# Last destination block of the first gather among the mixer's pieces, and expert rows fetched and stored per block from a slot table

## The diff under test

The fifth group of the first hop's parts is issued with the other four, and so TensorE and VectorE take it in among the mixer's pieces as well, three parts at a step. The loads of the second layer's weights move into the first of the two hops after it. The node rows are written in order to DRAM (`token_rows`) batch by batch during the second of these hops. In place of the 50 scatters, VectorE compares each slot number with 128 places and 64 blocks, and 50 matmuls turn that into a table of 128 x 64 that names the node of each slot. GpSimd gathers each block's 128 rows by one column of the table and, six blocks later, scatters the block's 128 results to their place in node order (`expert_results`), with one count column behind; the remaining 64 count columns follow the last block. SyncE reads the results back in plain order for the combine. The zeroing of the slot rows is gone.

```diff
--- before.py
+++ after.py
@@ -25,6 +25,7 @@
 STRIP = NT * TP
 CELLS = NT * P * STRIP
 SPILL = 8 + WC * P
+LAG = 6
 PARTS = NB * NT
 PSLOT = 3
 EARLY_C = 18
@@ -157,6 +158,10 @@
         gate = sb("gate", [TP, 2, NT])
         pos = sb("pos", [TP, 2, NT], I32)
         block_e = sb("block_e", [P, MB], I32)
+        token_of = sb("token_of", [P, MB], I32)
+        result_of = sb("result_of", [P, MB], I32)
+        tok_id = sb("tok_id", [TP, NT])
+        no_token = sb("no_token", [P, MB])
         route = sb("route", [P, 12, 8])
         b2x = pT[:, :, :, :].rearrange("p k s c -> p (k s c)")[:, 0:2 * D].rearrange("p (s f) -> p s f", s=2)
         b2b = batch["b"][:, 0:BS * D].rearrange("p (s f) -> p s f", s=BS)
@@ -188,6 +193,8 @@
         def part(k):
             return hid[:, 8 * BT * TP + k * BT * TP:8 * BT * TP + (k + 1) * BT * TP]
         cs = [scratch(400 * k, 1, 400, TP) for k in range(10)]
+        at_place = [big[0:TP, at_acc + j * NT * P:at_acc + (j + 1) * NT * P].rearrange("p (t q) -> p t q", t=NT) for j in range(2)]
+        at_block = [hid[0:TP, j * NT * MB:(j + 1) * NT * MB].rearrange("p (t b) -> p t b", t=NT) for j in range(2)]
         small = scratch(4096, 12, E0).rearrange("p (k e) -> p k e", k=12)
 
         PS = ctx.enter_context(nc.psum_tensor("PS", [P, 8 * 512], F32))
@@ -224,8 +231,8 @@
         Ac = dram("count_cells", [CELLS + SPILL, 1])
         Zd = dram("zero_strip", [P, STRIP])
         Kd = dram("keys", [NW, P, WC])
-        Xs = dram("slot_rows", [MB * P, D])
-        Ys = dram("slot_results", [MB * P, D])
+        Xd = dram("token_rows", [N, D])
+        Yd = dram("expert_results", [2 * N + MB * P, D])
         strip_of = {n: t[0:CELLS, :].rearrange("(m p x) o -> m p (x o)", m=NT, p=P) for n, t in (("w", Aw), ("c", Ac))}
 
         def over(r, n):
@@ -240,7 +247,7 @@
             return t[:, i * BT:(i + 1) * BT, :]
 
         FN = {"L0": 8, "L1": 2}
-        NCONST = 11
+        NCONST = 13
         HOP_IN = {0: H, 1: ACC, 2: H, 3: ACC, 4: H}
         PIECES = [(x, w, w >= 2 and (x == "A" or w % 2 == 0)) for w in range(NW) for x in "AB"]
         UNITS = 3
@@ -281,6 +288,18 @@
                 window_keys(w)
                 sp.dma_start(strip_of["c"][w - 2], Zd).then_inc(S("zero_c"), 16)
             sp.dma_start(strip_of["c"][NW - 2], Zd).then_inc(S("zero_c"), 16)
+
+            def token_rows_out(i):
+                rows_of = Xd.rearrange("(t p) f -> p t f", p=TP)
+                sp.wait_ge(S("normed"), NB + i + 1)
+                for lo, hi in ((0, 112), (112, TP)):
+                    sp.dma_start(rows_of[lo:hi, i * BT:(i + 1) * BT, :], XN[lo:hi, i * BT:(i + 1) * BT, :]).then_inc(S("tokens_out"), 16)
+
+            def second_layer_weights():
+                load_mats("L1", [m for m in MATS if m.startswith("L1") and m != "L1_wr"])
+                sp.dma_start(w2_0[:, :, :].rearrange("p a b -> p (a b)")[:, 0:len(gnn1) * D],
+                             a["L1_rows"][0:len(gnn1) * D].partition_broadcast(P)).then_inc(S("L1_weights"), 16)
+                sp.dma_start(cols[:, :], a["L1_cols"]).then_inc(S("L1_weights"), 16)
 
             def parts(g):
                 if g < NB - 1:
@@ -297,6 +316,10 @@
             def chunks(h):
                 cells = strip_of["w" if h < 3 else "c"]
                 for m in range(NT):
+                    if h == 1 and m == 3:
+                        second_layer_weights()
+                    if h == 2 and m > BT and m % BT == 2:
+                        token_rows_out(m // BT - 1)
                     for c, (lo, hi) in enumerate(CHUNKS):
                         n = ((h - 1) * NT + m) * NC3 + c
                         if n == 3:
@@ -310,29 +333,31 @@
             sp.wait_ge(S("pair_sums"), NW)
             for g in range(NB - 1):
                 parts(g)
+            parts(NB - 1)
             sp.wait_ge(S("m2_out"), NB)
-            load_mats("L1", [m for m in MATS if m.startswith("L1") and m != "L1_wr"])
-            sp.dma_start(w2_0[:, :, :].rearrange("p a b -> p (a b)")[:, 0:len(gnn1) * D],
-                         a["L1_rows"][0:len(gnn1) * D].partition_broadcast(P)).then_inc(S("L1_weights"), 16)
-            sp.dma_start(cols[:, :], a["L1_cols"]).then_inc(S("L1_weights"), 16)
-            parts(NB - 1)
             for h in range(1, 3):
                 chunks(h)
 
 
-            zero_rows = Xs.rearrange("(p k r) f -> p k (r f)", p=P, k=16)
-            sp.dma_start(zero_rows, Zd[:, 0:1024].unsqueeze(1).broadcast_to([P, 16, 1024])).then_inc(S("slots_clear"), 16)
-            after(sp, "slots_filled", 16 * 2 * NT)
+            token_rows_out(NB - 1)
+            sp.wait_ge(S("slot_tables"), 1)
             with sp.Fori(0, MB // BS) as i:
                 for s in range(BS):
                     after(sp, f"block_y{s}", i + 1)
                     b = i * BS + s
-                    sp.dma_start(xblk(s), Xs[bass.ds(b * P, P), :]).then_inc(S(f"block_in{s}"), 16)
                     e = sp.value_load(block_e[0:1, bass.ds(b, 1)], min_val=0, max_val=E0 - 1)
                     sp.dma_start(wexp[:, s, :], a["L0_experts"][bass.ds(e, 1), :, :].rearrange("a p f -> (a p) f")).then_inc(S(f"expert_in{s}"), 16)
                     sp.dma_start(b2b[:, s, :], a["L0_b2"][bass.ds(e, 1), :].rearrange("a f -> (a f)").partition_broadcast(P)).then_inc(S(f"expert_in{s}"), 16)
 
 
+            for s in range(BS):
+                sp.wait_ge(S(f"block_stored{s}"), 16 * (MB // BS))
+            for i in range(NB):
+                for j in range(2):
+                    res = Yd[j * N:(j + 1) * N, :].rearrange("(t p) f -> p t f", p=TP)
+                    for lo, hi in ((0, 112), (112, TP)):
+                        sp.dma_start((H if j == 0 else ACC)[lo:hi, i * BT:(i + 1) * BT, 0:D],
+                                     res[lo:hi, i * BT:(i + 1) * BT, :]).then_inc(S(f"expert_rows{i}"), 16)
             sp.wait_ge(S("L0_ffn_out"), NB)
             load_mats("L1b", ["L1_wr"])
             sp.dma_start(row_store[:, 0:total["L1"] - len(gnn1) * D],
@@ -365,7 +390,9 @@
             g.iota(iota_j[:, :], [[1, P]], base=0, channel_multiplier=0, allow_small_or_imprecise_dtypes=True).then_inc(S("constants"), 1)
             g.iota(own[:, :], [[1, WC]], base=-int(BIG), channel_multiplier=WC, allow_small_or_imprecise_dtypes=True).then_inc(S("constants"), 1)
             g.iota(own_j[:, :], [[1, WC]], base=-int(BIG), channel_multiplier=0, allow_small_or_imprecise_dtypes=True).then_inc(S("constants"), 1)
-            pool.wait_ge(S("constants"), 7)
+            g.iota(tok_id[:, :], [[TP, NT]], base=1, channel_multiplier=1, allow_small_or_imprecise_dtypes=True).then_inc(S("constants"), 1)
+            g.iota(no_token[:, :], [[P, MB]], base=2 * N + 1, channel_multiplier=1, allow_small_or_imprecise_dtypes=True).then_inc(S("constants"), 1)
+            pool.wait_ge(S("constants"), 9)
             g.affine_select(out=ident[:, :], in_=ident[:, :], compare_op=ALU.not_equal, fill=1.0, base=0,
                             pattern=[[-1, P]], channel_multiplier=1).then_inc(S("constants"), 2)
 
@@ -398,30 +425,23 @@
                 cell_column(Ac, cnt, "cells_c", j)
 
 
-            pool.wait_ge(S("slots_clear"), 16)
+            def gather_block(b):
+                if b >= BS:
+                    pool.wait_ge(S("slots_tr"), b - BS + 1)
+                g.indirect_dma_start(xblk(b % BS), None, Xd, bass.IndirectOffsetOnAxis(ap=token_of[:, b:b + 1], axis=0)).then_inc(S(f"block_in{b % BS}"), 16)
+
+            pool.wait_ge(S("tokens_out"), 16 * 2 * NB)
             pool.wait_ge(S("slot_tables"), 1)
-            for j in range(2):
-                for t in range(NT):
-                    g.indirect_dma_start(Xs, bass.IndirectOffsetOnAxis(ap=pos[:, j, t:t + 1], axis=0),
-                                         XN[:, t, :], None).then_inc(S("slots_filled"), 16)
-
-
-            for s in range(BS):
-                pool.dma_start(Ys[s * P:(s + 1) * P, :], yblk(s)).then_inc(S(f"block_stored{s}"), 16)
-            late = iter(range(EARLY_C * WC, CH))
-            for b in range(MB):
-                pool.wait_ge(S(f"block_y{b % BS}"), b // BS + 2)
-                pool.dma_start(Ys[b * P:(b + 1) * P, :], yblk(b % BS)).then_inc(S(f"block_stored{b % BS}"), 16)
-                for _ in range(2):
-                    j = next(late, None)
-                    if j is not None:
-                        cell_column(Ac, cnt, "cells_c", j)
-            for s in range(BS):
-                pool.wait_ge(S(f"block_stored{s}"), 16 * (MB // BS + 1))
-            for t in range(NT):
-                for j in range(2):
-                    g.indirect_dma_start((H if j == 0 else ACC)[:, t, 0:D], None, Ys,
-                                         bass.IndirectOffsetOnAxis(ap=pos[:, j, t:t + 1], axis=0)).then_inc(S(f"expert_rows{t // BT}"), 16)
+            for b in range(MB + LAG):
+                if b < MB:
+                    gather_block(b)
+                if b >= LAG:
```

(52 more changed lines are left out.)

## What the kernel has to compute

```python
# N = 3125 nodes, D = 256, 53125 edges (25000 random ones, their reverses, 3125 loops)
xn = _layernorm(x)
# L0 graph part: three hops of a weighted sum over edges
support = xn @ weight; output = support
for _ in range(3):
    support = segment_sum(edge_weight[:, None] * support[dst], src); output = output + support
x = x + (output + bias) + L0_mix(xn)          # L0_mix: linear attention, LN, FF 1024, LN
# L0 experts: 16 experts of 256 -> 512 -> 256, the best two for each node
t = _layernorm(x)
topk_vals, topk_idx = top_k(t @ gate_w + gate_b, 2); topk_w = softmax(topk_vals)
h = relu(einsum('bsh,ehf->bsef', t, w1) + b1)
expert_out = einsum('bsef,efh->bseh', h, w2) + b2
sel = take_along_axis(expert_out, topk_idx[..., None], axis=2)
x = x + layernorm(t + sum(topk_w[..., None] * sel, axis=2)) * gamma + beta
# L1: two graph layers on neighbour means (edge counts), a mixer and two experts shared by all nodes
xn = _layernorm(x)
x = x + L1_gnn(xn) + L1_mix(xn)
x = x + L1_ffn(_layernorm(x))
```

## Where the time went without the edit

| what | value |
|---|---|
| the profiled execution's own time, its span | 3361.32 us, 3359.5 us |
| TensorE matmul busy, share of the span | 2648.7 us, 79% |
| GpSimd busy, share of the span | 1512.6 us, 45% |
| part matmuls, 125 x 256, four-byte floats (L781) | 1250 records; 30 of them (three parts) take 6.49 us |
| chunk reads of the two hops end, last hop's last matmul group starts | group at 1659.39 us, 21.69 us long |
| scatters of rows to slots (L405) | 50, 1180 ns each, the first at 1716.46 us |
| issue time between two of these GpSimd instructions | 0.30 us |
| VectorE operation on 125 x 400 (L1291) | 575 ns |
| TensorE, 128 x 128 weights against 32 columns (L743) | 32 records in 7.00 us |
| the page's chain, largest lines | L809 27%, L781 8%, L654 8%, L642 6%, DMA hid<-slot_rows 4% |
| 1850 to 2100 us: DMA engines' share, rate | 0.95 to 0.99, 287 to 289 GB/s |
| 1020 to 1050 us, weight and count columns the only traffic | DMA share 0.22, 16 columns |
| 1700 to 1800 us: granted TensorE clock | 0.50 |

### Profiler output for the unedited kernel

One profiled execution on the slowest core, in us unless ns is written; L12 is line 12 of the kernel. 1 busy time (PEld: TensorE's weight loads), 2 busy tenths in 40 slices (PEclk: granted clock), 3 DMA queues, 4 the chain that ended last, 5 costly groups with the idle time before them and its releaser, 6 DMA issues.

```text
span 3359.5 us, 32339 instructions
## 1 busy us (share of the span) xinstructions
PE 2648.7 (79%) x12588; PEld 2231.3 (66%) x12588; DVE 1039.0 (31%) x2438; ACT 428.9 (13%) x758; POOL 1512.6 (45%) x1041
## 2 busy tenths in 40 slices
PE   0077968899887999999914888345799989999597
PEld 0067867787665888888803777334688867777475
DVE  3197863223233100011120000254221124555233
ACT  0010101111100000000001332111010121121222
POOL 2387677777778777777145777830000000000000
PEclk9987768899998999999957999667899989999799
DMA  9966654444434766666536999410344423332000
GB/s 368 354 166 183 198 139 59 69 77 64 67 51 70 166 150 150 147 144 143 170 92 215 288 288 288 103 33 0 107 141 134 132 79 101 96 102 77 29 16 23
DMA packets 251671, 443.44 MB, mean 132 GB/s; under 512 B 146019, under 2 KB 172865, under 8 KB 235513
## 3 DMA queue, kind: packets, MB, share of 16 engines
q1 hardware_dynamic: 111928, 377.77, 35.9%
q0 software_dynamic: 139616, 63.91, 14.4%
HBM read 380.71 MB, written 109.14 MB: 146 GB/s over the span
## 4 chain that ended last, share of the span: by engine, by line
PE 67%; DVE 17%; DMA 5%; issue 3%; another core or an unknown queue 3%; ACT 2%; POOL 2%; SPq 1%; DVEq 0%; POOLq 0%; ACTq 0%
PE PS L809 27%; PE PS L781 8%; PE PS L654 8%; PE PS L642 6%; DMA hid<-slot_rows 4%; PE PS L662 3%; PE PS L854 3%; PE PS L958 3%; PE PS L862 2%; PE PS L635 2%; DVE hid L1123 2%; PE PS L743 2%; POOL slot_rows L405 2%; DVE stats_mix L984 1%
## 5 line engine op out<-in xcount | busy, mean ns | idle before, releaser
L809 PE MATMUL PS<-big,hid 125*125 125x256 f32 (+1 forms) x5000 | 1093.1, 380 | 5.7 <-DMA hid<-count_cells 4.4
L809 PEld LDWEIGHTS PS<-big,hid 125*125 125x125 f32 x5000 | 935.4, 188 | 150.3 <-issue 4.6
L391 POOL DMA_INDIRECT weight_cells<-wts,addr x416 | 671.2, 1613 | 302.5 <-issue 145.1
L391 POOL DMA_INDIRECT count_cells<-cnt,addr x416 | 657.6, 1581 | 213.8 <-issue 134.5
L781 PE MATMUL PS<-big,hid 125*125 125x256 f32 x1250 | 288.9, 392 | 22.7 <-DMA hid<-weight_cells 22.7
L743 PE MATMUL PS<-hid,big 128*128 128x32 f32 x832 | 146.1, 348 | 188.1 <-DMA cols<-in_L_cols 102.3
L781 PEld LDWEIGHTS PS<-big,hid 125*125 125x125 f32 x1250 | 243.2, 196 | 61.2 <-issue 23.1
L743 PEld LDWEIGHTS PS<-hid,big 128*128 128x128 f32 x832 | 145.8, 274 | 191.5 <-DMA cols<-in_L_cols 102.4
L1306 DVE TENSOR_TENSOR hid<-PS,b 128x256 f32<-128x256 f32 x64 | 27.2, 425 | 382.0 <-PE PS L862 382.0
L845 PE MATMUL PS<-ident,hid 128*128 128x128 f32 x128 | 26.5, 290 | 148.9 <-DMA hid<-slot_rows 148.8
L854 PE MATMUL PS<-hid,big 128*128 128x128 f32 x1024 | 138.2, 292 | 2.5 <-issue 0.8
(11 more groups left out here) (244 smaller groups left out, 2887.9 us busy)
## 6 DMA issues: line engine op xcount, KB each, us to landing
big<-in_L_experts SPq DMA_DIRECT2D x66, 1026.0 KB, 5.5
hid<-weight_cells SPq DMA_DIRECT2D x100, 500.0 KB, 3.6
hid<-count_cells SPq DMA_DIRECT2D x100, 500.0 KB, 3.5
weight_cells<-big POOLq DMA_DIRECT2D x25, 1562.5 KB, 38.8
count_cells<-zero_strip SPq DMA_DIRECT2D x25, 1562.5 KB, 8.4
hid<-weight_cells SPq DMA_DIRECT2D x125, 312.5 KB, 2.9
hid<-weight_cells SPq DMA_DIRECT2D x50, 562.5 KB, 3.7
hid<-count_cells SPq DMA_DIRECT2D x50, 562.5 KB, 3.7
```

Source lines behind the costliest of these rows:

```text
L391: g.indirect_dma_start(to, bass.IndirectOffsetOnAxis(ap=addr[:, j:j + 1], axis=0), value[:, j:j + 1], None, compute_op=ALU.add).then_inc(S ...
L809: ins = T.matmul(bank(HB0 + q % HBN)[0:TP, 0:n], ring(k % RING, CHW)[0:TP, (d - lo) * TP:(d - lo + 1) * TP], HOP_IN[h][:, d, 0:n], start=( ...
```

## A guess before measuring

The prediction gave each changed stretch its own bound, with GpSimd bounding the blocks. It summed 4 + 51 - 18 + 25 = 62 us, less some 10 us for hop stalls, to 3304 us, between 3270 and 3335.

## Measured

Faster: a run takes 2.5% less time than it did.

The changed kernel takes 3269.7 us (3264.4 to 3282.2, four runs) against 3355.8 us; the ratio is 0.9745, interval 0.9732 to 0.9758. The profiled execution is the slowest of the four, so the two traces differ by 79 us (3359.5 and 3280.4).

A forecast was written before the change was run, and what follows sets the result against it.

The forecast's parts named there:

- 50 scatters in series: Before the blocks: removing them saves about 80 us with landing; after the table's costs, the first block starts 51 us earlier.
- GpSimd bounds the blocks: In the blocks: GpSimd needs 5.2 us a block against a period of 4.98, so the stage takes about 10 to 15 us longer.
- its tail another 5: At the end of the blocks: GpSimd's six last scatters add another 5 us.
- late gathers: In the blocks: indirect gathers landing late could cost 0.9 us more per block, 58 us over 64, giving about 3363 us.
- the two hops: Stalls where weight loads and row stores enter the two hops take some 10 us off the gain.
- the first stretch: Up to the next hop: mixed-in last 25 parts wait for weight columns; hop starts at 1124 us instead of 1127.9, gaining about 4.
- the time behind the blocks: After the blocks: the 47.72 us gap shrinks to a landing, a plain load near 7 us and the combine's 18; about 25 gained.

## Afterwards

### Why the prediction was right in sign and too small

**The main cause was foreseen: 50 scatters in series stood between the hops and the first block.** The forecast took them at 1.18 us each with 0.30 us between, about 80 us with landing, set a table of 8 us of VectorE for each half and 28 us of matmuls against them, and counted 51 us gained. The trace gives 56.6 us of its 79 (124.1 us from the end of the hops to the blocks before, 67.5 after). The first half of the table took VectorE 7.0 us before the first matmul (3.4 + 1.8 + 1.8); the second half ran beside the matmuls, and these took 21.6 us for all 50, at a granted clock of 0.50. Taking only 25 of the scatters out of the old kernel, those of the second choices, brought it from 3358.3 to 3318.6 us and moved the blocks 40.5 us nearer to the hops. The DMA transfers were not the limit there: the share was 0.33 from 1750 to 1800 us. The Trainium skill, "DMA: Bandwidth & Descriptors", section "SWDGE vs HWDGE vs iDMA", says that for DMAs issued by GpSimd software on that engine computes a descriptor pair for every DMA operation. The 1.18 us that GpSimd was held for each scatter fit that, though no run here shows what fills them.

**The step that failed: that GpSimd bounds the blocks, which take 10 to 15 us longer, and its tail another 5.** The blocks became 14.8 us shorter. Against the 10 to 15 us that is a miss of 25 to 30 us, about the whole 27 us between the 52 us of the forecast and the 79 us of the traces. The measured 86 us are 34 us above the forecast; the other 7 are in no stage of the two traces, as the profiled execution lies 12.5 us above the median of the new kernel and 5.6 us above that of the old. The step was wrong in three ways.
- Sizes: for the new kernel GpSimd was put at 5.2 us a block. Gather and scatter were taken at 1.56 and 1.48 us with issue, from instructions of 125 rows; they took 1.30 and 1.27. With the column and the waits for landed columns GpSimd needs 4.69 us, so 0.5 us a block or some 30 us in 64 blocks were set too high. The working for the old kernel does not add up either: two columns of 1.86, waits of 0.54 and a store of 1.33 are 5.6 us and not the 5.1 stated, more than the block period of 4.98, because the store's record overlaps that of the column ahead. GpSimd really took 4.89 us a block there.
- The bound: GpSimd was nearly full, 4.69 of 4.75 us, but with no count columns at all behind the blocks it idled 149 us for results, and the blocks shrank by only 4.1 us. What is then left on the chain is the way from a result to the landing of the next expert's weights, 8.5 us of it the DMA.
- The row fetch: before, it was released by the result four blocks back and TensorE waited 51.4 us for it; now it is released by the transposes, and 0.8 us of that wait are left. With the release put back to the result the blocks took 388.8 us and the whole kernel 3362.2 us, no faster than before. The forecast named late gathers as its danger but did not see that the new release was what avoided it.

Of the 14.8 us, halving the columns in the old kernel shows 10.8 alone. How the rest divides between earlier fetch and costlier scatters isn't settled: each was changed alone in one kernel only, and they don't add (with gathers, the later release costs 85 us; with plain stores the blocks are 12 us shorter).

**The other terms missed too, and in the traces they cancel.** Against the forecast, the stretch before the blocks gave 5.6 us more and the two hops 10 us more, the first stretch 12 us less, the time behind the blocks 2 us less and the remainder of the kernel 2 us less. That the miss of one step is nearly the miss of the sum is in this part luck.

**The mixed parts: the stall was foreseen, and the small worth too.** The forecast said that the last parts must wait for the last weight column and that TensorE would stand from 984 to 1017 us, for a net gain of 4 us. TensorE stood from 984.03 to 1027.77 us in the profiled run and 25.7 to 28.9 us in three other kernels with the same parts; with the parts put back behind the mixer the kernel took 3265.5 us against 3269.7, a difference within the spread of the runs. The gain of 57 us that the removed block suggests does not exist, as the block is paid for by the wait.

**Behind the blocks 25 us less a tail of 5 were forecast, 17.9 came.** The sum is near, the parts are not: the last scatter ended 3.4 us behind the last matmul, and the 50 gathers are not all of the gap. With one column instead of two the old kernel's gap fell from 47.7 to 39.9 us with the gathers still there, since GpSimd no longer lagged and began them 4.7 us behind the last matmul instead of 12.4. Plain stores with the gathers put back gave 39.9 us too, but blocks of 291.7 us instead of 303.9, and 3267.5 us in all. So the removal of the final gathers gives no net gain that the runs can show.

**The 10 us set aside for stalls in the two hops were not needed:** they took 553.2 us in both kernels, with the second layer's weights and the row stores inside.

### What to carry to other kernels

A run of small indirect DMAs that all must land before the next stage is serial time on the engine that issues them; building an index table with a few dozen matmuls and fetching per block turns it into work behind the blocks. Release each fetch by the last reader of its buffer, not by a later result: here the late release alone made the stage 85 us longer and ate the whole gain. Before an engine's load is added up from the means of its instructions, look whether their records overlap, and hold the sum against the measured period. Before moving work into another stage's gaps, look at when its last input lands, and before replacing gathers by scatters, measure what the scatters do to the stage they enter.

### What was not expected of the hardware

- Scattered result rows cost more than GpSimd's time: with plain stores the blocks took 291.7 us and the DMA engines moved 315 GB/s at a share of 0.98, with scatters 303.9 us and 303 GB/s at 0.94, the bytes per block being the same. In another kernel with scatters it was 306 GB/s at 0.96. What slows them inside the DMA engines is not shown.
- A plain store of 128 KB added about 0.6 us of GpSimd's time in either case. It is recorded with 1.19 us where it follows a column without a wait, as its record begins 0.57 us before the column's ends, and with 598 ns in the mean where GpSimd waited for the results (the old kernel with one column).
- An indirect gather of 128 rows of 1 KB took GpSimd 996 ns, one of 125 rows 1285 ns into the wide per-node buffers.
- The last weight column of the changed kernel landed 2.99 us after its start, the wait for it being on the chain. The Trainium skill, "DMA: Bandwidth & Descriptors", section "Anatomy of one DMA", puts the fixed part of a DMA issued by GpSimd at about 2.0 us, most of it the confirmation that the last byte has landed. The trace's 2.99 us, of which 1.55 us are GpSimd's own work, leave room for that, but no run here splits them further.
